# Another slot for ScalarE, a y copy moved to VectorE, and the second scan's taps made block by block

## The diff under test

ScalarE weighs the states of slot 4 in place of those of slot 23, which go to VectorE. The y copy of block 1 goes from ScalarE's slot 20 to VectorE, behind slot 19. The diagonal matrices of the second scan's convolution (16 of 128 x 128), which ScalarE made at slots 0 to 3 of step 7, are made a block (four) at a time: at slots 9, 11 and 30 of step 6 and slot 3 of step 7.

```diff
--- before.py
+++ after.py
@@ -120,11 +120,11 @@
 
 
 SCHEDULE = {
-    "x0": (0, 1), "x1": (0, 4), "c0": (2, 4), "g0": (3, 5), "h1": (4, 4), "x2": (4, 5), "c1": (5, 7), "g1": (6, 7), "y3": (7, None),
+    "x0": (0, 1), "x1": (0, 4), "c0": (2, 4), "g0": (3, 5), "h1": (4, 4), "x2": (4, 5), "c1": (5, 7), "g1": (6, 7), "h4": (7, 7), "y3": (7, None),
     "c2": (7, 9), "x3": (8, 9), "z0": (8, 10), "c3": (8, 11), "z1": (8, 12), "g2": (11, 12), "z2": (12, None), "z3": (12, None),
     "xp": (13, 15), "y0": (13, None), "dt0": (14, 16), "dt1": (14, 16), "g3": (16, 17), "dt2": (17, 18), "dt3": (17, 18),
     "r0": (20, 20), "g4": (20, 21), "out0": (20, 21), "t0": (21, 22), "t1": (23, 24), "y1": (24, None), "h22": (25, 25),
-    "h23": (25, 26), "h24": (26, 26), "f0": (26, 28), "h26": (28, 29), "f1": (28, 30), "y2": (30, None), "h28": (31, 31),
+    "h24": (26, 26), "f0": (26, 28), "h26": (28, 29), "f1": (28, 30), "y2": (30, None), "h28": (31, 31),
 }
 FRONT = ("x0", "x1", "c0", "c1", "x2", "x3", "c2", "c3", "xp", "r0", "dt0", "dt1", "dt2", "dt3")
 BACK = ("y3", "out0")
@@ -133,11 +133,12 @@
 SILU_AT = 13
 
 SOFTPLUS_AT = 19
-TAKE_Y_AT = {4: 3, 20: 1, 29: 2}
-
-DVE_COPIES_AT = 12
+TAKE_Y_AT = {4: 3, 29: 2}
+
+DVE_COPIES_AT = {12: ("z2", "z3", "y0"), 19: ("y1",)}
 GATE_AT = {8: 3, 15: 0, 22: 1, 30: 2}
 DTX_AT, LATE_DTX_AT, RESTART_AT = 31, 14, (31, 15)
+NEW_TAPS_AT = {(TILES - 2, 9): 0, (TILES - 2, 11): 1, (TILES - 2, 30): 2, (TILES - 1, 3): 3}
 
 
 
@@ -1138,8 +1139,8 @@
                             cut(t, 1)
                         if n == RESTART_AT[0] and not last(t):
                             cut(t + 1, 0)
-                        if t == CHANGE - 1 and n < DB:
-                            make_taps(n)
+                        if (t, n) in NEW_TAPS_AT:
+                            make_taps(NEW_TAPS_AT[t, n])
                         if n in TAKE_Y_AT:
                             j = TAKE_Y_AT[n]
                             if j < DB - 1:
@@ -1222,12 +1223,12 @@
                     dve.wait_ge(work_ready, it.ready())
                     nc.vector.tensor_copy(nblk(sz[t % 2], j), work[it.slot][:, 0:NEEDED]).then_inc(work_free[it.slot], 1)
 
-                def take_y0(t):
-                    dve.wait_ge(sums_done, SLOTS * t + GP)
-                    if not first(t):
-
-                        dve.wait_ge(work_ready, Item(t - 1, "y2").ready())
-                    nc.vector.tensor_copy(ytr[0][:, :], y_ps[:, 0:NEEDED]).then_inc(ytr_ready, 1)
+                def take_y(t, j):
+                    dve.wait_ge(sums_done, SLOTS * t + GP * (j + 1))
+                    if DB * t + j >= 2:
+
+                        dve.wait_ge(work_ready, Item((DB * t + j - 2) // DB, f"y{(j - 2) % DB}").ready())
+                    nc.vector.tensor_copy(ytr[j % 2][:, :], y_ps[:, 0:NEEDED]).then_inc(ytr_ready, 1)
 
                 def make_taps(j):
                     for k in range(j * DCONV, (j + 1) * DCONV):
@@ -1357,10 +1358,11 @@
                                 gate(t - 1, j)
                         if weigher(n) == "dve":
                             weigh(SLOTS * t + n)
-                        if n == DVE_COPIES_AT:
-                            take_z(t, 2)
-                            take_z(t, 3)
-                            take_y0(t)
+                        for name in DVE_COPIES_AT.get(n, ()):
+                            if name[0] == "z":
+                                take_z(t, int(name[1]))
+                            else:
+                                take_y(t, int(name[1]))
                         if t == 4 and n == 5:
                             negate_a(1)
                         if t == 4 and n == 5:
```

## The program it belongs to

```python
def _mamba(u, in_w, conv_w, conv_b, xp_w, dt_w, dt_b, A_log, Dp, out_w):
    xz = u @ in_w.T
    x, z = jnp.split(xz, 2, axis=-1)                       # 512 channels each
    xpad = jnp.pad(x, ((0, 0), (D_CONV - 1, 0), (0, 0)))
    xc = conv_b + sum((xpad[:, k:k + L, :] * conv_w[:, k] for k in range(D_CONV)))
    x = jax.nn.silu(xc)
    xdbl = x @ xp_w.T
    dt = jax.nn.softplus(xdbl[..., :DT_RANK] @ dt_w.T + dt_b)
    Bm, Cm = ...                                           # 16 states
    dA = jnp.exp(dt[..., None] * A)
    dBx = (dt * x)[..., None] * Bm[:, :, None, :]
    # h = dA * h + dBx;  y = sum over the states of h * C
    y = jnp.swapaxes(ys, 0, 1) + x * Dp
    y = y * jax.nn.silu(z)
    return y @ out_w.T
```

## Where the time went without the edit

| | |
|---|---|
| time, median of 3 | 1278.48 us (1277.72 to 1285.09) |
| the profiled execution: time, span | 1278.13 us, 1276.3 us (slowest core) |
| VectorE busy | 1143.2 us, 90% |
| GpSimd busy | 1130.3 us, 89% |
| TensorE matmuls busy | 1052.0 us, 82% |
| ScalarE busy | 1019.2 us, 80% |
| VectorE idle ahead of scans into `hs`, ended by a decay of ScalarE | 58.4 us |
| GpSimd idle ahead of dt x B | 55.3 us |
| y copies, before: 48 on ScalarE, 16 on VectorE | 0.362 us and 0.416 us each |

### Its profile

One profiled execution on the slowest core, in us unless ns is written; L12 is line 12 of the kernel. 1 busy time (PEld: TensorE's weight loads), 2 busy tenths in 40 slices (PEclk: granted clock), 3 DMA queues, 4 the chain that ended last, 5 costly groups with the idle time before them and its releaser, 6 DMA issues.

```text
span 1276.3 us, 16564 instructions; the slowest of 8 cores (1267.0 to 1276.3 us)
## 1 busy us (share of the span) xinstructions
PE 1052.0 (82%) x4745; PEld 725.3 (57%) x4745; DVE 1143.2 (90%) x1798; ACT 1019.2 (80%) x2090; POOL 1130.3 (89%) x678
## 2 busy tenths in 40 slices
PE   8987898978888796887978697988889698797566
PEld 6554566555555664655665565656566465555454
DVE  2488998989999899999999999999989999999994
ACT  1578879787986879799898979888887988889672
POOL 0089998989998899999999999999989999999990
PEclk9989888979988799898979999998979999898779
DMA  8361705426080432507052341807044160704103
GB/s 258 127 139 45 182 1 131 121 65 158 16 200 31 105 86 54 137 10 180 1 118 72 81 124 21 188 1 181 23 88 117 40 158 1 184 1 125 59 8 103
DMA packets 73577, 119.31 MB, mean 93 GB/s; under 512 B 6957, under 2 KB 55086, under 8 KB 73230
## 3 DMA queue, kind: packets, MB, share of 16 engines
q1 hardware_dynamic: 71710, 111.46, 35.3%
q10 hardware_dynamic: 1776, 6.79, 1.8%
HBM read 108.32 MB, written 9.90 MB: 93 GB/s over the span
## 4 chain that ended last, share of the span: by engine, by line
DVE 28%; ACT 24%; PE 17%; issue 17%; POOL 11%; DMA 1%; SPq 0%; ACTq 0%; DVEq 0%; POOLq 0%
DVE banks L1203 12%; POOL dbx L1415 9%; ACT banks L940 9%; DVE hs L1203 8%; DVE hc L1214 6%; ACT hc L917 4%; PE banks L589 3%; ACT hc L905 2%; PE banks L764 2%; PE banks L567 2%; POOL hc L1426 2%; PE banks L580 2%; ACT L999 2%; ACT L998 2%; PE banks L754 1%
## 5 line engine op out<-in xcount | busy, mean ns | idle before, releaser
L1415 POOL TENSOR_TENSOR dbx<-dtx,b_all 128x774 f32<-128x774 f32 x512 | 926.5, 1843 | 55.3 <-DVE hs L1203 46.2
L1203 DVE TENSOR_TENSOR_SCAN banks<-banks,dbx 128x387 f32<-128x387 f32 x768 | 690.6, 951 | 12.0 <-ACT banks L940 10.4
L940 ACT ACTIVATE banks<-dt,w 128x387 f32<-128x387 f32 x1024 | 558.1, 583 | 79.4 <-DVE hc L1214 68.0
L764 PE MATMUL banks<-ident,hc 128*128 128x128 f32 x1664 | 257.7, 297 | 77.9 <-DVE ytr L1230 29.8
L764 PEld LDWEIGHTS banks<-ident,hc 128*128 128x128 f32 x1664 | 212.1, 153 | 141.3 <-DVE ytr L1230 36.5
L1203 DVE TENSOR_TENSOR_SCAN hs<-banks,dbx 128x387 f32<-128x387 f32 x256 | 230.1, 945 | 58.5 <-ACT banks L940 58.4
L1214 DVE TENSOR_TENSOR hc<-banks,c_all 128x256 f32<-128x256 f32 x576 | 212.2, 411 | 0.0
L567 PE MATMUL banks<-x,taps 128*128 128x392 f32 x488 | 171.0, 494 | 6.6 <-ACT x L959 5.4
L1426 POOL TENSOR_TENSOR hc<-hs,c_all 128x512 f32<-128x512 f32 x128 | 160.2, 1251 | 0.0
L754 PE MATMUL banks<-hc,ident 128*128 128x256 f32 x384 | 114.3, 432 | 17.5 <-ACT ytr L1052 14.2
L567 PEld LDWEIGHTS banks<-x,taps 128*128 128x128 f32 x488 | 91.4, 196 | 61.6 <-ACT x L959 7.2
(11 more groups left out here) (162 smaller groups left out, 978.7 us busy)
## 6 DMA issues: line engine op xcount, KB each, us to landing
b_all<-bc_scratch SPq DMA_DIRECT2D x126, 392.0 KB, 6.0
c_all<-bc_scratch SPq DMA_DIRECT2D x127, 256.0 KB, 9.7
utok<-u_image SPq DMA_DIRECT2D x16, 392.0 KB
y_scratch<-ytok SPq DMA_DIRECT2D x16, 256.0 KB, 2.2
w<-in_w SPq DMA_DIRECT2D x2, 1932.0 KB, 13.0
late<-in_x ACTq DMA_DIRECT2D x1, 1792.0 KB, 18.9
late<-u_image SPq DMA_DIRECT2D x1, 1792.0 KB, 15.5
late<-in_x ACTq DMA_DIRECT2D x1, 1344.0 KB, 21.4
```

Of the source, the lines that this page charges most:

```text
L764: ins = nc.tensor.matmul(y_ps[:, c * 128:(c + 1) * 128], hc[n % HC_RING][:, e * NEEDED + c * 128:e * NEEDED + (c + 1) * 128], ident[:, :], ...
L940: nc.scalar.activation(ps[:, state(n, e):state(n, e) + LIVE], blk(dt[t % 2], j)[:, 0:LIVE], ACT.Exp, scale=w[scan_of(t)][:, c:c + 1]).then ...
L1203: nc.vector.tensor_tensor_scan(dst, h, dbx[n % BX_RING][:, e * T:e * T + LIVE], 0.0, ALU.mult, ALU.add).then_inc(scan_done, 1)
L1415: nc.gpsimd.tensor_tensor(view(dbx[n % BX_RING], 0, live), view(dtx, j * T, [[0, 2], [1, LIVE]]), view(b_all, 2 * g * T, live), ALU.mult). ...
```

## Forecast, written ahead of the run

VectorE was taken to set the pace where the change acts, except where ScalarE's decays come late. Gains of 18.3 and 2.2 us sum to 20.5, less 5 us: 1263 us, 8 times in 10 between 1256 and 1274 us.

## Measured

New time over old: 0.9882, so faster.

| | before | changed |
|---|---|---|
| median of 13 runs each | 1283.35 us | 1269.0 us |
| fastest run | 1277.72 us | 1261.43 us |
| ratio of changed to before | | 0.9882, 95% interval [0.9858, 0.9906] |
| the profiled execution: time, span | 1278.13 us, 1276.3 us | 1269.78 us, 1268.0 us |

The ratio leaves disturbed runs out. It means 1.2% less, about 15 us of 1283 us, with an interval of 12 to 18 us.

A forecast was written before the change was run, and what follows sets the result against it.

The forecast's parts named there:

- The wait at slot 27 closes: VectorE's 1.22 us wait behind ScalarE's run of slots 22 to 24 closes: 18.3 us over 15 steps.
- VectorE weighs slot 23 but no longer slot 4, which cancels: On VectorE, the weighing gained at slot 23 and the one given up at slot 4 were to cancel.
- slot 4 fits into an idle time of ScalarE of 1.45 us: Slot 4's work lands where ScalarE waits 1.45 us for VectorE, so most of it should fit.
- a share of 5 us: 5 us taken off the summed gain for GpSimd's load and small new waits at slots 6 to 9.
- The y copy vanishes into the softplus wait: The copy costs VectorE 0.42 us, ahead of a scan that waits 0.89 us for ScalarE's softplus, so should vanish.
- The taps give 2.2 us back: Taps lengthen step 7 by 3.2 us; spread, two of four blocks lie in ScalarE's idle time, returning 2.2 us.
- GpSimd's load would take a part of the gain: GpSimd, busy 89% of the span, shares a 5 us deduction with small new waits at slots 6 to 9.
- the way to a slower kernel: Slot 7's extra work waits for TensorE, delaying slots 8 and 9: VectorE loses 1.9 us a step; 1287 us; no own chance.

## Looking back

### Why the prediction was right in its sum, and where its terms were off

The forecast was 1263 us from 1278.5, 15.5 us less, between 1256 and 1274, with a chance of 0.60 of over 1% faster; measured were about 15 us less, 1269.0 us against 1283.35 (ratio 0.9882, 95% interval [0.9858, 0.9906]). The main cause is the step that I had named: ScalarE had to pack and weigh three states in a row, slots 22 to 24, and came late with the decays of slot 27. Handing slot 23 to VectorE, and nothing else, took the kernel from 1281.45 to 1262.49 us (ratio 0.9861 [0.9814, 0.9908]), and VectorE's wait at slot 27 from 17.0 us to none over steps 1 to 14. ScalarE's timeline on core 5 of the kernel before, step 7, ahead of VectorE's scan at 659.32, and then that of the changed kernel ahead of the scan at 651.98:

```profile
654.99 0.60 ACT L905 COPY hc<-banks 128x512 f32<-128x512 f32 x1
655.62 1.09 ACT L940 ACTIVATE banks<-dt,w 128x387 f32<-128x387 f32 x2
...
658.66 1.14 ACT L940 ACTIVATE banks<-dt,w 128x387 f32<-128x387 f32 x2
```

```profile
648.64 1.09 ACT L941 ACTIVATE banks<-dt,w 128x387 f32<-128x387 f32 x2
649.87 1.14 ACT L918 ACTIVATE hc<-banks,c_turned 128x128 f32<-128x128 f32 x4
650.89 1.11 ACT L941 ACTIVATE banks<-dt,w 128x387 f32<-128x387 f32 x2
```

The last line of each has the decays of slot 27. Before, no line has a bracket and each begins where the one ahead ends (between 655.62 and 658.66 stand the eight weighings, 2.16 us), so it was ScalarE's own work that made them late, and not a wait for TensorE. In the changed kernel four weighings stand there.

- **The wait at slot 27 closes, 1.22 us a step, 18.3 us in all: right.** It was 1.21 to 1.23 us in steps 6 to 8 on all cores, and none was left. Over steps 1 to 14 it summed to 17.0 us, and 15 such steps make 18.
- **VectorE weighs slot 23 but no longer slot 4, which cancels; slot 4 fits into an idle time of ScalarE of 1.45 us, at the cost of a share of 5 us: mis-sized.** The 1.45 us of idle time that I had read stand ahead of the decays of slot 9, and the weighing of slot 4 stands ahead of those of slot 8, one slot too early to use them. And VectorE, without the weighing, reaches slot 5 sooner than its decays are made: it waits 0.35 us of the 0.65 us that it saved. The new waits summed to 10.9 us over steps 1 to 14 (slot 5: 6.6 from 0.7, slot 8: 5.0 from none), more than the 9.1 us (14 x 0.65) that VectorE saved. With slot 4 given back to VectorE the 15 steps from the first scan of step 0 to that of step 15 took 1097.9 us in place of 1101.2. In the kernel before, with slot 23 moved and slot 4 left alone, every run that enters the ratio had a shorter mean span of the eight cores (1252.3 to 1256.8 us) than any with the two slots exchanged (1259.0 to 1264.2 us). That half of the exchange was a loss, where I had booked it as even but for a part of the 5 us.
- **The y copy vanishes into the softplus wait: right.** That wait fell from 0.89 to 0.56 us in a usual step. Moved alone, the copy gave nothing either: 1281.98 us against 1281.45.
- **The taps give 2.2 us back: wrong.** In the changed kernel steps 6 and 7 took 147.4 us against 147.0 before, and with the taps moved alone 148.6 us. I had taken the extra length of step 7 for their price. What they had cost in waits is less: VectorE waited 1.8 us at slots 2 to 5 of step 7 before, and 0.7 us with the taps moved alone, so 1.1 us came back, and as much in the changed kernel with slot 4 given back. The rest stays because the block made at slot 3 still stands in front of the decays of slot 5. In the changed kernel the wait there is 1.35 us, as the timeline below shows, and it was 1.35 us too with slots 4 and 23 exchanged and the taps left in place: the part above 0.7 us comes from VectorE's missing weighing of slot 4. The gain of 1.1 us was covered by longer waits elsewhere, such as 1.25 us at slot 8 of step 7 in the changed kernel (mean of the cores), and with the taps alone at slot 20, in a stretch with a low TensorE clock on most cores; whether the moved taps had a part in that clock stays open.
- **GpSimd's load would take a part of the gain: not seen.** From 200 to 1200 us of core 5 VectorE waited for no product of GpSimd's in either kernel, and with slot 23 moved alone the 15 steps were shorter still (1097.0 us against 1101.2).

So, over steps 1 to 14, 17.0 us came as forecast at slot 27 and 10.9 us were lost to new waits at slots 5 and 8, where the forecast had taken off 5 us for all such losses; the work that VectorE saved at slot 4 it spent at slot 23. The waits at slots 14 and 20 fell by 9.4 us for 4.6 us of copies, where I had counted on the copies' own time alone; 3.4 us of the fall came with the exchange of the slots alone. Other waits grew by 1.5 us. That leaves 9.4 us in the traces, against 15.5 us forecast and about 15 us between the timed runs. The sum was near partly by luck: a loss that was too small and a gain that was not counted stand against each other, and the traces explain some 9 us of it.

VectorE's timeline in step 7 of the kernel before, core 5, slots 3 to 5:

```profile
602.05 1.82 DVE L1203 TENSOR_TENSOR_SCAN hs<-banks,dbx 128x387 f32<-128x387 f32 x2 [0.98 <-ACT banks L940]
604.24 1.82 DVE L1203 TENSOR_TENSOR_SCAN banks<-banks,dbx 128x387 f32<-128x387 f32 x2 [0.36 <-ACT banks L940]
...
607.41 1.82 DVE L1203 TENSOR_TENSOR_SCAN banks<-banks,dbx 128x387 f32<-128x387 f32 x2 [0.71 <-ACT banks L940]
```

Step 7 of the changed kernel, core 5, ScalarE first and then VectorE, slots 5 and 8:

```profile
604.39 0.59 ACT L962 ACTIVATE x<-banks,w 128x392 f32<-128x392 f32 x1 [1.29 <-PE banks L568]
606.18 1.14 ACT L918 ACTIVATE hc<-banks,c_turned 128x128 f32<-128x128 f32 x4 [1.21 <-PE banks L625]
607.20 2.12 ACT L941 ACTIVATE banks<-dt,w 128x387 f32<-128x387 f32 x4
```

```profile
598.88 1.82 DVE L1204 TENSOR_TENSOR_SCAN banks<-banks,dbx 128x387 f32<-128x387 f32 x2 [1.35 <-ACT banks L941]
...
607.84 1.82 DVE L1204 TENSOR_TENSOR_SCAN banks<-banks,dbx 128x387 f32<-128x387 f32 x2 [2.05 <-ACT banks L941]
```

The four weighings of slot 4 start at 606.18 after 1.21 us in which ScalarE stood still for TensorE's turn of the packed states. The decays of slots 8 and 9 stand behind them in ScalarE's program, so VectorE's scan of slot 8 waits 2.05 us. This is the mechanism that I had named as the way to a slower kernel (1.9 us a step). It is real, but at slot 8 it came only in some steps: 5.0 us over 14.

The traces show which. Of the 112 passes through slot 8 in the changed kernel (eight cores, steps 1 to 14), 34 had a wait there, of 0.79 to 2.18 us. In all 34 ScalarE had stood still for 1.21 to 1.57 us ahead of slot 4's weighings, waiting for TensorE; in the other 78 for 0.44 us at most. And the 34 are those with a low granted clock of TensorE: 0.75 to 0.83 over the 10 us ahead of the scan, against 0.84 once, 0.92 twice and 1.00 in all the rest. Three such stretches of core 5, ahead of slot 8 in steps 7, 8 (both with a wait) and 9 (without); the columns are the stretch, its length, busy time and instructions of TensorE's matmuls, its weight loads, VectorE, ScalarE and GpSimd, the granted TensorE clock, and the DMA's share and GB/s:

```profile
598.00:608.00 10.00, 10.00 (x36) 6.54 (x36) 6.80 (x11) 6.84 (x17) 10.00 (x7) 0.76 0.06 16
670.00:680.00 10.00, 9.47 (x35) 6.38 (x36) 8.70 (x13) 8.02 (x21) 10.00 (x7) 0.83 0.48 122
741.00:751.00 10.00, 8.03 (x36) 5.67 (x37) 9.65 (x14) 9.54 (x25) 10.00 (x7) 1.00 0.71 141
```

A clock of 0.76 or 0.83 over a stretch means that it was at its lower level (1.2 GHz) for part of it. So the weighing of slot 4 on ScalarE made the kernel wait at slot 8 where TensorE's clock had been low, and nothing was lost there in the rest. That it is the clock and not something that goes with it is argued from this match; the run that had TensorE turn the states one slot earlier had a lower clock throughout, and could not settle it.

### What to carry to other kernels

An engine that is 80% busy can still be the one that holds up the others: look for the places where it has a run of work behind which something urgent is queued, and unload that run, even onto the busiest engine. Taking one weighing of 0.65 us per step onto a VectorE that was 90% busy made the kernel 1.4% faster, since VectorE had been standing still for 1.22 us four slots further on. When work is put into an engine's idle time, that time must lie in the same slots and ahead of nothing urgent; idle time one slot later is of no use. Work that is handed over through a third engine also takes on that engine's delays: slot 4's states went through TensorE, and cost a wait at slot 8 only where TensorE was late with them. And a move that looks even in busy time should be run by halves: here one half earned it all.

### What the runs showed of the hardware

The granted clock of TensorE reached VectorE through two engines. In step 7 of the kernel with the taps moved, core 0 had a clock of 0.50 from 630 to 635 us and 0.67 from 635 to 640, so the lower of its two levels (1.2 GHz) in the first and both levels in the second; core 1 had 1.00 in both, the upper level (2.4 GHz). There four dt products and the sums behind them took about twice as long, as the timeline of TensorE on core 0 shows:

```profile
631.75 2.98 PE L590 MATMUL banks<-rows,w 17*128 17x392 f32 x4
634.66 2.82 PE L765 MATMUL banks<-ident,hc 128*128 128x128 f32 x12
```

and on core 1:

```profile
635.45 1.58 PE L590 MATMUL banks<-rows,w 17*128 17x392 f32 x4
636.96 1.53 PE L765 MATMUL banks<-ident,hc 128*128 128x128 f32 x12
```

2.98 against 1.58 us and 2.82 against 1.53 us, and VectorE's wait at slot 20 was 2.76 us against 0.91. Ahead of the fall TensorE on core 0 had been busy for all of the 15 us from 605 to 620 and for 4.15 of the 5 us to 625, at a clock of 1.00, and then for 3.65 of the 5 us to 630, where the clock was 0.81. Core 1 had pauses too (busy 3.26 of the 5 us from 625 to 630) and stayed at 1.00, so these rows don't show what brought the clock down. The Trainium skill, page "TensorE: Matmul & The Clock Gate", section "What's actually happening", has a state at half rate and one at full rate; these rows agree, with 0.50 and 1.00.

What is left at slots 14 and 20 in all kernels goes with ScalarE's change of tables around silu and softplus. With the taps moved alone, on core 0, a load took 1.28 us on either side of 1.51 us of softplus (loads at 636.26 and 639.09), and no decay was made from 636.25 to 640.38. The Trainium skill, page "ScalarE: Activation LUTs", section "What ACT_TABLE_LOAD costs", gives about 1283 ns for the load; the trace agrees.
